# Expert jobs in two sets, 19 for the first three pairs of sequences and 11 for the last, each with its own rows and tables

### Which function is being tuned?

```python
x = x + _L3_xattn_ref(_layernorm(x), ctx_1024, ...)      # 32 heads, output projection Wo
x = x + _L3_ffn_ref(_layernorm(x), Wg, bg, W1, b1, W2, b2)

def _L3_ffn_ref(x, Wg, bg, W1, b1, W2, b2):              # 2048 tokens, D = 256, 8 experts
    logits = x_flat @ Wg + bg
    probs = softmax(logits)
    assignments = argmax(probs)
    h = gelu(x_flat @ W1[e] + b1[e])                     # for every expert e
    eo = h @ W2[e] + b2[e]
    return probs[assignment] * eo[assignment]            # of the chosen expert alone
```

### Which lines change?

The expert jobs are divided into two sets with rows and tables of their own: the first set (12 + 7 = 19 jobs) serves the twelve tiles of the first three pairs, the second (4 + 7 = 11 jobs) the four tiles of the last. The choice of expert is made in three parts (pairs 1 and 2, pair 3, pair 4) where it was made in two, the first two parts and the first table between the units of the last pair's attention. The last pair's output turns and projections stand between the first jobs, its norm, gate logits and choice between later jobs of the first set (steps 6 to 14), its sends behind the stores of jobs 8 and 9. Some tiles move to other places in SBUF, and the last projection uses PSUM banks 2 and 3. The job helpers themselves (transposes, first product, gelu, second product, output) are moved in the file and not altered.

```diff
-PLACES = B * S
-SLOTS = NE * PLACES + 128
 CELL = D + 8
-JOBS = NT + NE - 1
+SETS = (NT - TT, TT)
+SET_JOBS = tuple(n + NE - 1 for n in SETS)
+JOBS = sum(SET_JOBS)
+FIRST_JOB = (0, SET_JOBS[0])
+CAP = tuple(n * 128 for n in SETS)
+BASE = (NE * CAP[1] + 128, 0)
+DEAD = (BASE[0] + NE * CAP[0], NE * CAP[1])
+SLOTS = DEAD[0] + 128
 NB, NO = 6, 4
 SEEN = (2 * K2 + 2 * HT + 4) // PAIRS
-ROUTES = ((0, NT - TT), (NT - TT, TT))
-OH = (NT - TT - 1, 2 * (NT - TT) - 1 + TT - 1)
+ROUTES = ((0, 2 * TT), (2 * TT, TT), (3 * TT, TT))
+OH = (2 * TT - 1, 4 * TT - 1 + TT - 1, 6 * TT - 2 + TT - 1)
+ACC = (0, 1, 3)
+COUNTED = (2, 4)
+LOGITS = (7, 5, 2)
+RANKS = (7, 6, 3)
+LOGGED = (2, 3, 4)
...
-        sp.wait_ge(Hf.tab, 1)
-        for j in range(JOBS):
-            if j >= NB:
-                sp.wait_ge(Hf.out, j - NB + 1)
-            if j == 0:
-                sp.wait_ge(Hf.sent, 16 * NT)
-            job_rows(j, sp.value_load(jtab[0:1, 0, j:j + 1], min_val=0, max_val=NE * PLACES))
+        for r in range(2):
+            sp.wait_ge(Hf.tab, r + 1)
+            sp.wait_ge(Hf.sent, 16 * (NT - TT, NT)[r])
+            for j in range(FIRST_JOB[r], FIRST_JOB[r] + SET_JOBS[r]):
+                if j >= NB:
+                    sp.wait_ge(Hf.out, j - NB + 1)
+                job_rows(j, sp.value_load(jtab[0:1, 0, j:j + 1], min_val=0, max_val=DEAD[0]))
...
-        route_rstd(3)
-        send(0, 2 * TT, NT - TT)
-        send(1, NT - TT, NT)
-        for j in range(JOBS):
+        send(1, 2 * TT, NT - TT)
+
+        def store(j):
             pool.wait_ge(Hf.out, j + 1)
             pool.indirect_dma_start(out[:], bass.IndirectOffsetOnAxis(jtok[:, j % NO:j % NO + 1], 0), jout[:, j % NO, :],
                                     None, bounds_check=B * S - 1, oob_is_err=False).then_inc(st_job[j % NO], 16)
+
+        store(0)
+        route_rstd(3)
+        for j in range(1, JOBS):
+            store(j)
+            if j == 8:
+                pool.wait_ge(Hf.sent, 16 * (NT - TT))
+                send(2, NT - TT, NT - TT + 2)
+            if j == 9:
+                send(2, NT - TT + 2, NT)
...
+        def job_counts(r):
+            dve.wait_ge(Hf.cnt, r + 1)
+            dve.drain()
+            dve.tensor_tensor(counts[:], bank[(7, 2)[r]][0:1, 0:NE], starts[:, r, :], ALU.subtract)
+            dve.drain()
+            dve.tensor_scalar(counts[:], counts[:], 1.0 / 128, 63.5 / 128, ALU.mult, ALU.add)
+            dve.drain()
+            dve.tensor_scalar(counts[:], counts[:], MAGIC, None, ALU.add)
+            dve.drain()
+            dve.tensor_scalar(csum[:, 0, NE:], counts[:], MAGIC, None, ALU.subtract)
+            for q, n in enumerate((1, 2, 4)):
+                dve.drain()
+                dve.tensor_tensor(csum[:, 1 - q % 2, NE:], csum[:, q % 2, NE:], csum[:, q % 2, NE - n:2 * NE - n], ALU.add)
...
-                    if u == 14:
+                    if u == 13:
                         route_stats(2)
-                    if u == 22:
-                        logits_down(0)
-                    if u == 24:
-                        expert_choice(0)
-                    if u == 28:
-                        places(0)
+                    if u in (16, 21):
+                        logits_down((16, 21).index(u))
+                    if u in (18, 22):
+                        expert_choice((18, 22).index(u))
+                    if u in (20, 24):
+                        places((20, 24).index(u))
+                    if u == 25:
+                        job_counts(0)
+                    if u == 26:
+                        job_experts(0)
+                    if u == 27:
+                        job_starts(0)
...
+            if L is L3X:
+                dve.wait_ge(ld_experts, LD_EXPERTS)
+                for j in range(3):
+                    job_input(j)
+                projected(PAIRS - 1, 0)
+                job_input(3)
+                job_output(0)
+                job_input(4)
+                projected(PAIRS - 1, 1)
+                route_stats(PAIRS - 1)
+                for j in range(5, JOBS + 4):
+                    job_output(j - 4)
+                    if j == 9:
+                        logits_down(2)
+                    if j == 10:
+                        expert_choice(2)
+                    if j == 12:
+                        places(2)
+                        job_counts(1)
+                    if j == 13:
+                        job_experts(1)
+                    if j == 14:
+                        job_starts(1)
+                    if j < JOBS:
+                        job_input(j)
...
-        if phases > 7:
-            route_stats(PAIRS - 1)
-            logits_down(1)
-            expert_choice(1)
-            places(1)
-            job_table()
-            dve.wait_ge(Hf.tab, 1)
-            dve.wait_ge(ld_experts, LD_EXPERTS)
-            for j in range(JOBS + 3):
-                if j < JOBS:
-                    job_input(j)
-                if j >= 3:
-                    job_output(j - 3)
...
+        def job_step(j):
+            if j < JOBS:
+                job_columns(j)
+            if 1 <= j <= JOBS:
+                job_gelu(j - 1)
+            if j + 1 < JOBS:
+                if j + 1 == FIRST_JOB[1]:
+                    act.wait_ge(Hf.tab, 2)
+                job_first(j + 1)
...
+            if L is L3X:
+                act.wait_ge(ld_experts, LD_EXPERTS)
+                act.wait_ge(Hf.tab, 1)
+                job_first(0)
+                output_columns(PAIRS - 1, 0)
+                job_step(0)
+                output_columns(PAIRS - 1, 1)
+                for j in range(1, JOBS + 1):
+                    if j == 6:
+                        norm_rows(4 * 7 + 4)
+                    if j == 7:
+                        evacuate_xT(4 * 7 + 4, 2)
+                    if j == 8:
+                        exponentials(2)
+                    if j == 9:
+                        cell_rows(PAIRS - 1)
+                    job_step(j)
...
-            b, c0 = (2, 0) if p == PAIRS - 1 else (7, TT * p)
+            b, c0 = ((7, 0), (7, TT), (5, 0), (2, 0))[p]
...
+        def job_step(j):
+            if j == FIRST_JOB[1]:
+                pe.wait_ge(Hf.tab, 2)
+            if j < JOBS:
+                job_transposes(j)
+                weights.append(job_expert(j))
+            if 1 <= j <= JOBS:
+                job_up(j - 1)
+            if j >= 2:
+                job_down(j - 2, weights[j - 2])
...
-                    if u in (13, 16, 21):
-                        gate_logits((13, 16, 21).index(u))
-                    if u in (14, 19):
-                        transpose_rows(4 * 7 + 2 + (14, 19).index(u), 5)
-                    if u == 26:
+                    if u == 13:
+                        gate_logits(0)
+                        transpose_rows(4 * 7 + 2, 5)
+                    if u == 15:
+                        gate_logits(1)
+                    if u == 17:
+                        transpose_rows(4 * 7 + 3, 5)
+                    if u == 19:
                         ranks(0)
+                        gate_logits(2)
+                    if u == 23:
+                        ranks(1)
+                        count(0)
...
+            if L is L3X:
+                pe.wait_ge(ld_experts, LD_EXPERTS)
+                pe.wait_ge(Hf.tab, 1)
+                turn_output(PAIRS - 1, 0)
+                job_step(0)
+                turn_output(PAIRS - 1, 1)
+                job_step(1)
+                project(PAIRS - 1, 0)
+                job_step(2)
+                project(PAIRS - 1, 1)
+                for j in range(3, JOBS + 2):
+                    if j == 7:
+                        transpose_rows(4 * 7 + 4, 2)
+                    if j == 8:
+                        gate_logits(PAIRS - 1)
+                    if j == 11:
+                        ranks(2)
+                        count(1)
+                    job_step(j)
```

More of the change, by code:

```diff
@@ L153, in build @@
     cells = put("cells", [128, NT, CELL], F32, at)
[L154 to L161, removed]
+    oh = put("oh", [128, OH[2] + TT, NE], BF16, at)
+    acc = put("acc", [128, len(ROUTES) + 2, NE], BF16, at)
+    gl = put("gl", [128, 2 * TT, NE], F32, at)
+    gmx = put("gmx", [128, 2 * TT], F32, at)
+    gex = put("gex", [128, 2 * TT, NE], F32, at)
+    gsum = put("gsum", [128, 2 * TT], F32, at)
+    grc = put("grc", [128, 2 * TT], F32, at)
+    gv = put("gv", [128, 2 * TT, NE], F32, at)
     tri = put("tri", [128, 128], BF16, at)
@@ L168, in build @@
     ohsum = put("ohsum", [128, NE], F32, at)
-    starts = put("starts", [1, NE], F32, at)
+    starts = put("starts", [1, 2, NE], F32, at)
     counts = put("counts", [1, NE], F32, at)
     csum = put("csum", [1, 2, 2 * NE], F32, at)
[L172 to L176, removed]
+    jrow = put("jrow", [1, SET_JOBS[0], NE], F32, at)
+    past = put("past", [1, SET_JOBS[0], NE], F32, at)
+    pasts = put("pasts", [1, SET_JOBS[0], NE], F32, at)
+    jexp = put("jexp", [1, SET_JOBS[0]], F32, at)
```

(205 more changed lines are left out.)

59 lines of the change are left out of this document (1 added, 58 removed).

### What does the profiler show before the change?

The page is one execution under the profiler, slowest core; times in us unless marked ns, Lnnn a source line. Parts: engine busy times, 40 slices in busy tenths (PEclk is TensorE's granted clock), DMA queues, the critical chain, the costliest instruction groups (busy, mean ns, idle before and its releaser), DMA issues.

```text
span 1613.9 us, 26461 instructions
## 1 busy us (share of the span) xinstructions
PE 1435.8 (89%) x9842; PEld 1075.6 (67%) x9849; DVE 1075.4 (67%) x2362; ACT 765.0 (47%) x1302; POOL 115.9 (7%) x168
## 2 busy tenths in 40 slices
PE   7999999878887996788998999999997989899748
PEld 5666666557783443477786877778773777778647
DVE  4456565778877776678766555564639889886536
ACT  2211111257773666376682222222214877778536
POOL 1000000000000000010000000000001010101234
PEclk9999999989998998899998999999998999999869
DMA  9462202230000000000006900000000000003023
GB/s 326 170 209 79 78 1 78 90 124 14 14 2 1 1 1 1 20 6 14 14 2 221 318 1 1 0 1 1 17 18 6 8 8 1 7 2 132 28 66 93
DMA packets 56110, 87.56 MB, mean 54 GB/s; under 512 B 10755, under 2 KB 47612, under 8 KB 55678
## 3 DMA queue, kind: packets, MB, share of 16 engines
q1 hardware_dynamic: 53566, 69.43, 13.2%
q10 hardware_dynamic: 544, 12.16, 2.2%
q0 software_dynamic: 1872, 4.27, 0.7%
HBM read 64.15 MB, written 34.15 MB: 61 GB/s over the span
## 4 chain that ended last, share of the span: by engine, by line
PE 57%; DVE 17%; issue 11%; ACT 6%; DVEq 5%; ACTq 1%; DMA 1%; POOL 1%; POOLq 1%; SPq 0%
PE bank L2032 8%; PE bank L2033 8%; PE bank L1722 7%; PE bank L1700 7%; DVE MB L931 3%; PE bank L1827 3%; DVE plo L949 3%; PE bank L1878 2%; PE bank L1798 2%; PE bank L1800 2%; PE bank L1628 2%; PE bank L1831 2%; PE bank L1832 2%; PE bank L1760 1%; PE bank L2132 1%
## 5 line engine op out<-in xcount | busy, mean ns | idle before, releaser
L949 DVE TENSOR_TENSOR plo<-e,phi 120x512 f16<-120x512 f32 x256 | 180.0, 709 | 50.6 <-ACT phi L1438 46.5
L1432 ACT ACTIVATE e<-bank 120x512 f32<-120x512 f32 x256 | 150.6, 588 | 45.3 <-PE bank L1832 35.9
L1438 ACT ACTIVATE phi<-e 120x512 f16<-120x512 f32 x256 | 161.3, 630 | 8.7
L931 DVE TENSOR_REDUCE MB<-bank 128x4 bf16<-128x480 f32 x256 | 156.1, 647 | 13.9 <-PE bank L1800 9.7
L1363 ACT ACTIVATE act<-bank,bin 127x512 f32<-127x512 f32 x64 | 43.1, 687 | 167.2 <-DVE dec L761 163.2
L1700 PE MATMUL bank<-xT,winT 128*127 128x512 f32 (+1 forms) x256 | 114.6, 593 | 1.3 <-ACTq L1334 1.3
L1722 PE MATMUL bank<-woutT,msk 128*128 128x256 f32 (+1 forms) x512 | 115.2, 379 | 0.0
L680 DVE TENSOR_SCALAR high<-raw 128x512 int32<-128x512 int32 x96 | 41.0, 427 | 108.0 <-ACT raw L1569 60.8
L1722 PEld LDWEIGHTS bank<-woutT,msk 128*128 128x128 f32 (+1 forms) x512 | 96.9, 190 | 15.4
L560 POOL TENSOR_TENSOR veps<-mv,ceps 128x4 f32<-128x4 f32 x32 | 8.9, 278 | 1335.7 <-DVEq L651 1204.0
L2032 PE MATMUL bank<-hah,h1w 128*128 128x512 f32 x256 | 101.3, 396 | 3.2 <-DVE hal L683 3.2
(11 more groups left out here) (310 smaller groups left out, 3531.8 us busy)
## 6 DMA issues: line engine op xcount, KB each, us to landing
copy_routed<-zeros SPq DMA_DIRECT2D x1, 17028.0 KB, 65.0
seen<-in_h1T SPq DMA_DIRECT2D x8, 512.0 KB, 7.3
seen<-in_h2T SPq DMA_DIRECT2D x8, 512.0 KB, 5.1
h1w<-copy_h1T SPq DMA_DIRECT2D x1, 4096.0 KB, 16.7
h2w<-copy_h2T SPq DMA_DIRECT2D x1, 4096.0 KB, 13.9
ctxp<-in_ctxT SPq DMA_DIRECT2D x13, 240.0 KB, 2.8
jx<-copy_routed SPq DMA_DIRECT2D x23, 132.0 KB, 2.1
m<-in_mask SPq DMA_DIRECT2D x9, 240.0 KB, 2.7
```

The source lines that it names most:

```text
L931: dve.tensor_reduce(MB[:, t, h0 // 8, SK + h0 % 8:SK + h0 % 8 + 4], b[:, 0:4 * SK].rearrange("p (h k) -> p h k", h=4), AX.X, ALU.max).then ...
L949: dve.tensor_tensor(plo[:, g % 3, :], e32[:, g % 3, :], phi[:, g % 3, :], ALU.subtract).then_inc(s.lo, 1)
L1432: act.activation(e32[:, g % 3, :], bank[2 + g % 3][0:SK, :], ACT.Exp).then_inc(s.exp, 1)
L1438: act.activation(phi[:, g % 3, :], e32[:, g % 3, :], ACT.Copy).then_inc(s.phi, 1)
```

### How fast was the old version?

| | us |
|---|---|
| median of 3 runs (1614.59 to 1616.32) | 1614.67 |
| the profiled execution, its own time | 1615.67 |
| span of the profiled execution | 1613.9 |
| TensorE busy in the span | 1435.8 (89%) |
| VectorE busy | 1075.4 (67%) |
| ScalarE busy | 765.0 (47%) |
| GpSimd busy | 115.9 (7%) |

### What did the forecast say?

One latency chain was taken to set the time behind attention, TensorE once jobs run. Terms -39.2 + 13.9 + 8 + 3 + 3 + 5 = -6.3 us gave 1608 us, 8 times in 10 between 1600 and 1615.

### What happened to the run time?

The kernel needs nearly the same time, 0.39% less.

| | before | after |
|---|---|---|
| median of 9 runs, us | 1616.06 (1614.03 to 1621.15) | 1610.4 (1609.05 to 1615.43) |
| ratio after / before | | 0.9961 (95%: 0.995 to 0.9973) |
| profiled execution, own time / span, us | 1615.67 / 1613.9 | 1609.05 / 1607.3 |
| TensorE, VectorE busy, us | 1435.8, 1075.4 | 1447.2, 1091.0 |

The change is 0.39% faster, 5.7 us by the medians and 6.3 by the ratio. The forecast was 6.7 us down, from 1614.67 to 1608 with a range of 1600 to 1615; 1610.4 lies in it.

A forecast was written before the change was run, and what follows sets the result against it.

The forecast's parts named there:

- The stretch that goes, 39.2 us: Between first output turn and first job input: 19 jobs beside the latency chain remove nearly all of 39.2 us.
- Seven jobs at 1.98 us, +13.9: In the expert jobs: seven added jobs, each 1.98 us and bounded by TensorE, add 13.9 us.
- The last pair's TensorE work at full clock, +8: Between the jobs: the last pair's TensorE work remains, about 8.8 us at full clock, less attention's end, say 8.
- The attention's end stretched, +3: Last attention units: three shorter expert choices and the first table hold the in-order engines, adding 3 us.
- The first job waits for its rows, +3: Before the first job: twelve sends 1.36 us apart take 16 us, then rows load; 3 us of waiting.
- Stalls in the jobs, +5: Steps 6 to 9: ScalarE's last-pair work exceeds its slack, VectorE's choice and table follow; 5 us of stalls.
- Ending slower: Attention +8, first rows +5, job stalls +8 give +3.7, about 1618 us; chance 0.14 of slower by over 0.2%.

### Why the forecast came out right, and which terms did not

The main cause of the result is the overlap, and it is shown. With the same two sets of jobs but the last pair's projection, norm, gates and sends put back ahead of the first job, the kernel took 1631.8 us, 1.0086 of the kernel before; with the overlap it is 0.9961. The overlap returns about 20 us and most of that is spent: seven more jobs, a longer attention and stalls in the jobs.

The forecast was a sum: -39.2 us for the stretch from the first output turn (the transposes of the last pair's attention output) to the first job's input, then +13.9 for seven jobs, +8 for the last pair's TensorE work, +3 for a longer attention, +3 for the wait of the first job, +5 for stalls in the jobs, together -6.3 us. Measured, by the medians -5.7, by the ratio -6.3. The total is closer than its terms: the first job's wait was set 3 us too high, the attention 2.2, the stalls 1.1 and the last pair's TensorE work 0.8 too low. That these misses nearly cancelled was luck.

- **The stretch that goes, 39.2 us.** Right. TensorE, which in that stretch had been busy 14.19 of 39.1 us at a granted clock of 0.62, now runs jobs there: the first job's input stands 0.2 us ahead of the first turn, where it stood 39.2 us behind it.
- **Seven jobs at 1.98 us, +13.9.** Right. With four jobs in the second set instead of eleven the kernel fell to 0.9862 of the kernel before, about 16 us less, and the time from the first output to the last by 14.5 us.
- **The last pair's TensorE work at full clock, +8.** Near. Two turns (1.10 and 1.11 us), two halves of the projection (2.03 and 1.73), transposes (1.09) and gate logits (1.70) sum to 8.8 us. Not all of it ran at full clock: 0.50 was granted during the turns, 0.88 in the first half of the projection, 1.00 from the second half on.
- **The attention's end stretched, +3.** Too small. The attention works on one head after another, 32 units for each pair. The last 20 units of the last pair take 39.16 us where they took 33.96: +5.2. 4.9 of it is the first job table, computed by VectorE in units 25 to 27: with constants in its place the same units take 34.28 us.
- **The first job waits for its rows, +3.** This step failed; the wait is 0. The loads of the first rows are issued from 1519.94 us on and land 2.2 to 2.8 us later, and VectorE uses the first at 1523.74, without a wait, because until then it is still in the attention. Two limits stand side by side there, and the price is that of the longer one, not their sum. With the first table alone taken away the kernel was only 1.3 us quicker, within the noise: VectorE then stood 3.9 us before rows that were still on their way. With both the table and eight of the twelve sends taken away it fell to 0.9935, with the eight sends alone it stayed at 0.9967. The two terms, 3 + 3, were set together at 6 and measured together at 5.2: the misses nearly cancel.
- **Stalls in the jobs, +5.** Too small, and the place only in part right. From output 0 to output 12 (jobs counted from 0, the output being VectorE's last step of a job) the jobs lose 8.0 us. The forecast named ScalarE first, with norm, copies and exponentials beside jobs 6 to 9, and VectorE behind it. The larger stall is VectorE's: outputs 8 to 12 take 12.7 us where the pace gives 7.9, so 4.8 us are lost, and with constants in place of the second table they take 8.3 us and the kernel fell to 0.9928, 5.3 us less. TensorE had no wait left there, although GpSimd's sends and stores stood unchanged. The other part is 3.2 us for all other causes (outputs 0 to 8 take 23.6 us, of which eight jobs are 15.8 and the second half of the projection, the transposes and the logits 4.5), ScalarE's two table loads of 1.28 us around the exponentials among them. No run took those away alone, so how the 3.2 us divide stays open. Some 2 us come back at the start: from the first job's input to the first output the kernel before took 7.05 us, and this one 9.30, of which 4.24 are the two turns and the first half of the projection. So the term comes to +6.1 net.
- **The sum from the traces.** From the first of the last 20 units' exponentials to the last output, with 0.1 us more from the attention to the first turn, -39.5 + 13.9 + 8.8 + 5.3 + 0 + 6.1 = -5.4 us, and the two traces differ by as much (126.6 and 121.2 us).
- **Ending slower** would have needed 8 us on the attention, 5 on the first rows and 8 of stalls. The attention cost 5.2, the rows nothing. The second table was ready at 1565.8 us and the last send was issued at 1564.85; output 19, the first of the second set, came 2.05 us behind output 18, so the second set waited for neither.

The Trainium skill bears on two of these. Its page "ScalarE: Activation LUTs", section "What ACT_TABLE_LOAD costs", puts a table load at 1283 ns; both loads in the trace after take 1.28 us, so that agrees. The same section adds a drain of about 1380 ns to each switch, about 2.66 us in all. Here the gelu starts at 1551.34 us, right behind the load that began at 1550.05, and the exponentials 0.29 us behind theirs, which was a wait for VectorE; no drain shows, and the measurement says 1.3 us a switch. And the page "VectorE: DVE Perf Modes", section "Rules for kernel authors", advises for chained operations to reduce the number of operations. The second table is such a chain: sixteen instructions on at most 88 numbers, most of them 0.15 to 0.25 us each, and with all of them left out the kernel was 5.3 us faster. No run had fewer of them, so the advice itself was not tried.

### What carries over to other kernels?

Work that waits can be hidden behind work that computes even where it must be padded for it: here 13.9 us of added jobs bought back a 39.2 us stretch. But a chain of small steps put between the jobs is paid on the engine that feeds them in order; price it by that engine's slack for each job (VectorE is busy 1.5 us of each 1.98), not by the few tenths of one step. And where two things must be done before a start, take the later one, not the sum, and expect that taking one away only uncovers the other.

### What did the runs show of the hardware?

TensorE's granted clock differed with what it was given to do in the stretch. With the last pair's chain alone it was 0.62 before and 0.56 with the overlap undone; with jobs between the turns and projections it was 0.81 and then 1.00. The same work took twice as long at the low level (1.2 GHz of 2.4): the gate logits 3.60 us at 0.50, before and with the overlap undone, and 1.70 at 1.00. Turns, projection, transposes and logits together took 13.4 us before, 15.4 with the overlap undone and 8.8 after, so some 6.6 us (15.4 - 8.8) of the 20 that the overlap returns come from the clock.

An indirect DMA of 128 rows occupies GpSimd for some 0.97 us, and the next comes 1.28 us behind it at the least. Twelve in a row took 15.8 us (1501.57 to 1517.40). With the attention's own delay gone, the landing of the last (2.44 us from its issue) and the first load of rows (2.05 us) ended 3.9 us after VectorE was free.
